# Lag of the token-score shift in the sync engine's program: four steps in place of five

**Trace summary.** One profiled execution on the slowest core, in us unless ns is written; L12 is line 12 of the kernel. 1 busy time (PEld: TensorE's weight loads), 2 busy tenths in 40 slices (PEclk: granted clock), 3 DMA queues, 4 the chain that ended last, 5 costly groups with the idle time before them and its releaser, 6 DMA issues.

```text
span 1023.9 us, 27302 instructions
## 1 busy us (share of the span) xinstructions
PE 966.0 (94%) x8611; PEld 690.7 (67%) x8611; DVE 807.9 (79%) x2576; ACT 692.7 (68%) x1715; POOL 618.7 (60%) x1057
## 2 busy tenths in 40 slices
PE   4599999999999999999998899999999999999997
PEld 3578877778877888888775455656555556556564
DVE  4499888899889988888886598777776777777776
ACT  1279988899989999999997534454444444444543
POOL 3477778888888888777863434444444444444443
PEclk9999999999999999999999899999999999999999
DMA  6556555555555556656533000000000000000001
GB/s 199 183 146 159 149 147 146 144 152 153 149 144 147 146 145 164 153 148 163 142 88 79 14 19 11 20 18 20 18 19 20 19 18 20 19 20 19 19 17 32
DMA packets 82956, 91.81 MB, mean 90 GB/s; under 512 B 28319, under 2 KB 73983, under 8 KB 82559
## 3 DMA queue, kind: packets, MB, share of 16 engines
q1 hardware_dynamic: 82383, 85.64, 32.4%
q10 hardware_dynamic: 432, 4.42, 1.1%
HBM read 43.79 MB, written 6.24 MB: 49 GB/s over the span
## 4 chain that ended last, share of the span: by engine, by line
PE 60%; DVE 17%; issue 8%; POOL 5%; ACT 4%; DMA 3%; SPq 3%; POOLq 0%; DVEq 0%; ACTq 0%
PE tok_b L1181 12%; PE s_bank L1181 9%; PE pool_b L1181 8%; PE max_b L1181 6%; PE lat_b_ L1181 6%; PE q_bank L1181 5%; PE ctx_b L1181 4%; PE turn_b L1181 4%; PE ctx_b L1338 3%; DVE row_max L961 2%; DVE res L1044 2%; DMA q_b<-max_hlT 2%; DVE stats L1009 2%; SPq L300 1%; DMA score<-score 1%
## 5 line engine op out<-in xcount | busy, mean ns | idle before, releaser
L503 POOL TENSOR_TENSOR q_b<-q_b,q_a 128x254 f16<-128x254 f32 x288 | 187.0, 670 | 259.4 <-ACT q_a L704 259.3
L704 ACT ACTIVATE q_a<-q_b 128x254 f16<-128x254 f32 x288 | 115.7, 415 | 111.5 <-DVE q_b L1032 111.5
L961 DVE TENSOR_REDUCE row_max<-max_b 127x4 f32<-127x508 f32 x192 | 131.4, 684 | 35.1 <-PE max_b L1181 33.2
L1181 PE MATMUL tok_b<-w_tok_s,xT 96*128 96x192 f32 (+1 forms) x512 | 121.4, 364 | 21.3 <-DVE score L885 14.3
L649 ACT ACTIVATE stage<-s_bank,exp_scale 127x508 f32<-127x508 f32 x192 | 131.7, 686 | 13.9 <-PE s_bank L1181 12.9
L1032 DVE SCALAR_TENSOR_TENSOR q_b<-lat_b_,inner_scale,q_a 128x254 f32<-128x254 f32 x144 | 62.7, 477 | 90.2 <-ACT q_a L693 90.0
L693 ACT ACTIVATE q_a<-tok_b,power 128x508 f32<-128x508 f32 x72 | 49.2, 683 | 108.6 <-PE tok_b L1181 108.6
L1181 PEld LDWEIGHTS tok_b<-w_tok_s,xT 96*128 96x128 f32 (+1 forms) x512 | 89.0, 206 | 24.4 <-issue 16.9
L405 POOL TENSOR_TENSOR wins<-wins,win_e 127x768 f32<-127x768 f32 x64 | 93.4, 1460 | 19.4 <-issue 11.9
L954 DVE TENSOR_TENSOR q_lows<-q_bank,q_pair 128x254 f16<-128x254 f32 x192 | 79.3, 413 | 4.7 <-ACT q_pair L629 2.1
L629 ACT ACTIVATE q_pair<-q_bank 128x254 f16<-128x254 f32 x192 | 72.5, 378 | 10.2 <-PE q_bank L1181 8.4
(11 more groups left out here) (198 smaller groups left out, 3046.8 us busy)
## 6 DMA issues: line engine op xcount, KB each, us to landing
wins<-in_x SPq DMA_DIRECT2D x64, 384.0 KB, 3.3
q_a<-q_pair SPq DMA_DIRECT2D x256, 95.2 KB, 2.2
xT<-in_x_t SPq DMA_DIRECT2D x64, 192.0 KB, 3.7
q_b<-q_lows SPq DMA_DIRECT2D x128, 95.2 KB, 2.2
out<-res SPq DMA_DIRECT2D x15, 336.0 KB, 2.6
z2T<-in_w ACTq DMA_DIRECT2D x2, 1728.0 KB, 7.5
q_pair<-z2T SPq DMA_DIRECT2D x32, 63.5 KB, 2.4
score<-score SPq DMA_DIRECT2D x64, 1.0 KB
```

The lines of the kernel that those rows point to most:

```text
L503: pool.tensor_tensor(inner_lo[:, half_, part], inner[:, half_, part], inner_hi[:, half_, part], ALU.subtract).then_inc(s["inner_lo_done"], 1)
L704: act.activation(inner_hi[:, half_, part], inner[:, half_, part], ACT.Copy).then_inc(s["inner_hi_done"], 1)
L961: dve.tensor_reduce(row_max[:, n % 2, :].rearrange("p (a q) -> p q a", a=2)[:, 2 * u:2 * u + 2, :], max_bank[0:P, 0:UW].rearrange("p (q a ...
L1181: return pe.matmul(out_, lhsT, rhs, start=start, stop=stop)
```

**Timings so far.**

- median of 3 runs: 1027.72 us (1022.72 to 1033.29)
- profiled execution: 1025.71 us, span 1023.9 us
- PE busy: 966.0 us (94%)
- DVE busy: 807.9 us (79%)
- ACT busy: 692.7 us (68%)
- POOL busy: 618.7 us (60%)
- PE busy in 0 to 60 us: 34.69 us
- PE busy in 200 to 340 us: 135.85 us
- shift copies `score<-score`: 64, 1.0 KB each

**Task.**

```python
# token pooling (patch_len 4, stride 2)
A = jnp.tanh(jnp.einsum('bst,dt->bsd', text_embeddings, W_w) + W_b + b)
scores = jnp.einsum('bsd,od->bso', A, V_w)[..., 0] + V_b[0]
sw = scores[:, idx]                       # 127 windows of 4 scores
w = jax.nn.softmax(sw, axis=-1)
attended = jnp.einsum('bpl,bplt->bpt', w, xw)
h = jnp.einsum('bpt,dt->bpd', attended, P_w) + P_b
# attention on layernorm(h), latent rank 64
scores = jnp.einsum('bnr,hrs,bms->bhnm', latent, head_mats, latent) / math.sqrt(float(r))
ctx = jnp.einsum('bhnm,bhmd->bhnd', jax.nn.softmax(scores, axis=-1), v)
h = h + ctx
h = h + ffn(layernorm(h))                 # top 2 of 8 experts, and a shared one
```

**Patch.**

`shift_scores` is called for sample `it - 4` in the sync engine's step `it`, not for sample `it - 5`. Its place in the step, its wait (`score_done` of its sample) and all else stay.

```diff
@@ -338,7 +338,7 @@
                     load_frames(it - 6)
                 if it >= 4:
                     load_tokens(it - 2)
-                shift_scores(it - 5)
+                shift_scores(it - 4)
                 spread_hi(it - 11)
 
                 if it == FFN_ROW:
```

**Estimate beforehand.** The prediction took TensorE to bound the steady part, with VectorE close behind. It summed 1027.7 us + 5 us loss in the full pipeline - 3.5 us gain in the filling to about 1029 us, range 1018 to 1040.

**Effect.** About level: a run takes 0.46% more time than it did.

| | before | after |
|---|---|---|
| median | 1028.35 us (20 runs) | 1033.38 us (20 runs) |
| lowest to highest | 1022.72 to 1033.98 us | 1028.33 to 1036.16 us |
| span of the profiled execution | 1023.9 us | 1032.7 us |

The ratio is 1.0046, with a 95% interval of 1.0031 to 1.0061: slower by 4.7 us (0.0046 x 1028.35), within the 1% of the forecast's likeliest case. The two profiled executions stand 8.8 us apart, more than the medians do, so their difference is not read as the size of the effect.

A forecast was written before the change was run, and what follows sets the result against it.

The forecast's parts named there:

- the forecast's likeliest case: Whole kernel: time within 1% of before, chance 0.65; faster by over 1% had 0.13, slower by over 1% had 0.22.
- a loss of 5 us in the full pipeline: Steady part: later issue of the shift and the copies behind it costs about 5 us, at most 10.
- a gain of 3.5 us in the filling: Pipeline filling: an earlier shift removes nearly all of VectorE's 4.8 us idle time, counted as 3.5 us.
- That the delay would fall on the spread and all behind it: Sync engine's steady steps: query spread begins 0.7 us later, and the copy of the maxima by up to as much.
- That the stalls would cost about 5 us, at most 10: TensorE's score matmuls: 0.3 to 0.4 us stall per step without slack, about 5 us in all, at most 10.
- That much of the delay would vanish in the 47 samples where the sync engine stood waiting for the queries: Sync engine, steady part: 61.6 us of waiting for queries in 47 samples would absorb much of the delay there.
- 17 to 25 samples: Steady part: the number of samples without idle time in the sync engine, where the delay would cost time.
- That the filling would give 3.5 us back: Pipeline filling: VectorE's waits for the shift before its window maximum, 4.8 us, nearly vanish; 3.5 us counted.
- The discount of 1.3 us for window loads that stand behind a later wait: Pipeline filling: window loads come behind a later wait, so 3.5 us of the 4.8 us gain was counted.
- The strongest way to the other side, only the gain of the filling left at about 1023 us,: Steady part: the copy of the maxima lands early enough in all steps, so no loss there; about 1023 us.

**Why the prediction was right, and where its terms were too small.**

The change put the shift of a sample, the copy of its token scores by one row, one step earlier in the sync engine's program, where it stands ahead of the query spread, the copies of the high halves of the queries. The kernel became slower by 0.46% (1.0031 to 1.0061), 4.7 us, where 1029 us with a range of 1018 to 1040 had been forecast, from a loss of 5 us in the full pipeline and a gain of 3.5 us in the filling. Sign and range held, and so did both mechanisms in outline: a loss by later query copies, a gain in the filling. Both terms were too small, by 5.5 and 1.8 us, and these errors partly cancel; that the sum came within 3.2 us of the measured difference (1.5 forecast, 4.7 measured) is in part luck.

**The main cause of the slower time.** One engine issues all these copies in one order. With lag four the shift has to wait there for a score that VectorE finishes 0.34 us after the queries of the step are ready (median), and then takes 0.65 us to issue, so the query spread starts 1.06 us after its queries and not 0.03 us. The copies behind it land too late for some of TensorE's score matmuls. With lag four in the full pipeline alone the kernel took 1035.84 us against 1026.28, a ratio of 1.0102; with the old lag and only the shift's wait moved to the next sample's score the ratio was 1.0095. With lag four and the shift issued behind the spread the loss was gone: 1021.76 us against the same 1026.28.

**That the delay would fall on the spread and all behind it: right.** In the trace after, TensorE stood idle 19 times before the score matmuls between 60 and 540 us, 14.1 us in all, against 6 times and 3.1 us before.

**That the stalls would cost about 5 us, at most 10: too small, by half.** This is the weakest step. Measured, the loss of the full pipeline was 10.5 us (7.2 to 13.6). The forecast took 0.3 to 0.4 us for each stall, from one stretch with 2.56 us between the issue of the maxima and their reader and an estimated 2.2 us until they land, for 17 to 25 samples. For the maxima that was nearly right: at the stalls TensorE was released 2.1 us after their issue (median), and the eleven stalls that ended with them took 0.46 us each. The other eight ended with the low halves of the queries, which were not in the sum at all: 1.1 us each, 9.0 of the 14.1 us, the longest 1.89 us. In the kernels with lag four in the full pipeline alone and with the wait alone moved they made 5.8 and 6.3 us. Low halves issued from 479.05 us on were still awaited at 484.21, though such a copy lands 2.2 us after its issue in the median. A packet of 16 KB that loads the program's instructions was under way while these copies were awaited in seven of the eight stalls, and in none of the eleven others. That it holds the copies up is read from the trace alone; no run tested it.

**That much of the delay would vanish in the 47 samples where the sync engine stood waiting for the queries: wrong for this delay.** That idle time lies ahead of the spread and ends when the queries come, so it cannot take up a wait and an issue that come after them: in those samples the spread had started 0.03 us after its queries, and it is there that the delay grew most, by 0.92 us in the median (40 of samples 0 to 56), against 0.70 us in the other 17. Of the 19 stalls after, 14 fell in these samples, of the 6 before only 1; in all the others there were 5 and 5. So the forecast's 17 to 25 samples, counted as those without idle time, met the 19 by luck. A delay of 0.40 us (the spread held until the score, without the shift's issue behind the wait) cost 0.1% (-0.1% to +0.3%); 1.06 us cost 1.0%. Where steps take about 8.1 us, samples 20 to 40, the changed kernel still lost 2.1 us; from sample 40 to 55, where most steps had taken about 7.5 us before, 5.5 us.

**That the filling would give 3.5 us back: the right place, too small.** With lag four in the filling alone the kernel took 1020.88 us, 5.3 us less. The three idle times of VectorE until the shift landed, before its window maximum, 5.0 us in all, went away altogether. The discount of 1.3 us for window loads that stand behind a later wait was not needed: these loads are issued at 28.45 and 33.05 us, earlier than before (29.12 and 35.04), since all of the filling moves up.

**The strongest way to the other side, only the gain of the filling left at about 1023 us,** was a true description of a kernel with another order: with the shift behind the spread it took 1021.76 us.

**What to carry to other kernels.**

In an engine's program that issues DMAs in one order, a wait delays all that stands behind it, so look for the wait that ends last in each step and put copies that nobody needs soon behind the urgent ones. A copy that is issued a step earlier is not early if its data come late in that step: here the shift has several microseconds until its reader in the full pipeline, and the query spread has not. And a lag can have two prices: in the filling, where the chain from sample to sample sets the time, and in the full pipeline, where the order of the issues does; a kernel with the new lag in one of the two alone, and one with it in the other, separates them in one pair of runs.

**What the runs showed of the hardware that was not expected.**

A small copy of 1.0 KB, issued at 21.87 us just behind a weight load of 1728 KB that another engine had issued at 21.49 us, released its reader only at 29.28 us. With no weight load beside it such a copy landed after 2.6 us. A delay of 0.40 us of the issues in each step cost 0.1% (-0.1% to +0.3%), 1.06 us cost 1.0% (0.6% to 1.3%); in proportion the first would cost about 0.4%, so that small delays cost less than their share is likely, but the intervals do not rule it out that they cost the same. And with equal instructions and transfers, the copies of the queries' low halves (95.2 KB each), which land after 2.2 us in the median, took much longer in a few samples after the change, up to about 5 us from the first issue to the release of their reader. In seven of the eight stalls of TensorE that ended with them a packet of 16 KB that loads the program's instructions was under way, 0.9 to 1.7 us long; over the traces of all seven kernels no second copy of the low halves of samples 0 to 56 took more than 3.2 us to land without one. No run tested that as the cause.
